# First batch loaded alone in three pieces, last FFN by tiles, a new order of calls on every engine

## The diff under test

The first sequence is loaded by one queue in three pieces (two tiles, one, one), and that queue waits for all three before it issues the first weight; before, its two halves went out on two queues and the weight followed at once. The constants are split: the identity goes first, the masks after the last sequence. Statistics of the first sequence are taken piece by piece, and its norm is 3 tiles on VectorE and 1 on ScalarE, where it was 2 and 2. On VectorE, `mix_high` of eleven chunks is now computed from PSUM again, where ScalarE copied it. The last pass makes its value product tile by tile, with the odd tiles in `ps_d`, and its gate, addition and store follow tile by tile. The tables of which engine does what, the table of PSUM and the order of calls on all four engines are new throughout. `warm(29)` is `warm(25)`.

```diff
-NORM_BY = ["dve", "act", "act", "dve", "act", "act", "act", "act", "dve", "act", "act", "dve", "act", "act", "dve", "act"]
+NORM_BY = ["dve", "dve", "act", "act", "act", "act", "dve", "dve", "act", "dve", "act", "dve", "act", "dve"]
+MIX_HIGH_BY = {"k": ["act", "act", "act", "act", "dve", "act", "dve", "act", "dve", "act", "act", "act", "dve", "act", "act", "dve"],
+               "r": ["act", "act", "act", "dve", "dve", "act", "dve", "act", "dve", "act", "act", "act", "act", "act", "dve", "dve"]}
-ADD_BY = ["dve", "dve", "pool", "pool", "pool", "dve", "dve", "pool", "dve", "dve", "dve", "dve", "dve", "pool", "dve", "dve", "dve"]
+ADD_BY = ["pool", "dve", "pool", "pool", "pool", "dve", "dve", "dve", "pool", "pool", "pool", "dve", "pool", "pool", "pool", "pool", "dve", "dve"]
...
-    PARTS = [HALVES] * (2 * B - 1) + [[HALVES[0], slice(T - 2, T - 1), slice(T - 1, T)]]
+    FIRST = [slice(0, 2), slice(2, 3), slice(3, 4)]
+    PARTS = [HALVES] * (2 * B - 1) + [[slice(t, t + 1) for t in range(T)]]
...
+        def value(q, tiles):
+            alone = q == LAST and tiles.start % 2 == 1
+            return tok(ps_d if alone else PSUM["v", q][0])[:, tiles, :]
...
-            load_x(sp, 0, 0)
+            for p, part in enumerate(FIRST):
+                sp.dma_start(res[0][:, part, :], x_t[0][:, part, :]).then_inc(x_first_in[p].sem, 16)
+            for p in range(len(FIRST)):
+                sp.wait_ge(*x_first_in[p].at(0))
             load_weight("fk", f_wk, raw["fk"])
             load_x(sp, 1, 0); load_x(sp, 1, 1)
...
-                tokens_high(ps, WH["fv"], WL["fv"], act_h[q % 2], TILES[h])
+                if q < LAST:
+                    tokens_high(ps, WH["fv"], WL["fv"], act_h[q % 2], TILES[h])
+                    return
+                tile = act_h[q % 2][:, :, h * P:(h + 1) * P]
+                product(value(q, PARTS[q][h])[:, 0, :], [(tile[:, c, :], w[:, c, :]) for c in range(N) for w in (WH["fv"], WL["fv"])],
+                        stop=False)
...
-            warm(29)
-            pe.wait_ge(constants_in.sem, 16)
+            warm(25)
+            pe.wait_ge(ident_in.sem, 16)
...
-            v_low(6, 0); v_low(6, 1); r_high(7, 0); r_high(7, 1); r_low(7); v_high(7, 0); v_low(7, 0); v_high(7, 1)
-            v_low(7, 1)
+            v_low(6, 0); v_high(6, 1); v_low(6, 1); r_high(7, 1); r_low(7); v_high(7, 0); v_low(7, 0); v_high(7, 1)
+            v_low(7, 1); v_high(7, 2); v_low(7, 2); v_high(7, 3); v_low(7, 3)
...
-            load_x(act, 0, 1)
-            for dst, src, done in ((mu[:, :, :], mu_in, mu_in_done), (constants[:, :], masks, constants_in)):
+            for dst, src, done in ((ident, masks[:, 0:P], ident_in), (mu[:, :, :], mu_in, mu_in_done)):
                 act.dma_start(dst, src).then_inc(done.sem, 16)
...
+            def first_stats(p):
+                dve.wait_ge(*x_first_in[p].at(0))
+                for t in range(T)[FIRST[p]]:
+                    dve.bn_stats(stats_of["1", 0][:, t, :], res[0][:, t, :]).then_inc(stat["1"].sem, 1)
+                dve.wait_ge(*stat["1"].at(0, FIRST[p].stop))
+                for t in range(T)[FIRST[p]]:
+                    dve.bn_aggr(mean_var["1", 0][:, t, :], stats_of["1", 0][:, t, :]).then_inc(moment["1"].sem, 1)
...
+            def mix_high(q, j, c):
+                i, s = "kr".index(j), q % 2
+                turned = chan(PSUM["turn_f", q][0])
+                dve.wait_ge(*scaled[j].at(q, c + 1))
+                if q >= 2:
+                    dve.wait_ge(*(k_done if j == "k" else r_done).at(q - 2))
+                dve.tensor_scalar(mix_h[s][j][:, c, 0:1], turned[:, c, 0:1], mu[:, i, c:c + 1], None, ALU.mult)
+                dve.scalar_tensor_tensor(out=mix_h[s][j][:, c, 1:S], in0=turned[:, c, 0:S - 1],
+                                         scalar=one_minus_mu[:, i, c:c + 1], in1=mix[s][j][:, c, 1:S],
+                                         op0=ALU.mult, op1=ALU.add).then_inc(mixed_h[j]["dve"].sem, 1)
...
-            stats("1", 0, 0); stats("1", 0, 1); moments("1", 0); one_less_mu(); normalize_f(0, 0); stats("1", 1, 0)
+            first_stats(0); first_stats(1); first_stats(2); moments("1", 0); one_less_mu(); normalize_first()
...
-            act_low(dve, 7); apply_gate(6, 1); add_ffn(dve, 6, 0); apply_gate(7, 0); add_ffn(dve, 7, 0)
-            apply_gate(7, 1); apply_gate(7, 2); add_ffn(dve, 7, 1); add_ffn(dve, 7, 2)
+            act_low(dve, 7); apply_gate(6, 0); apply_gate(6, 1); apply_gate(7, 0); apply_gate(7, 1)
+            apply_gate(7, 2); add_ffn(dve, 7, 2); apply_gate(7, 3); add_ffn(dve, 7, 3)
```

More of the change, by code:

```diff
@@ L158, in macaron @@
         x_in = [signal(f"x_in{b}", 16) for b in range(2 * B)]
+        x_first_in = [signal(f"x_first_in{p}", 16) for p in range(3)]
         x_stored = signal("x_stored", 16)
@@ L171, in macaron @@
         zf_made = {e: signal(f"zf_made_{e}", T // 2) for e in ("dve", "act")}
+        z_first_made = {e: signal(f"z_first_made_{e}") for e in ("dve", "act")}
         za_made = {e: signal(f"za_made_{e}", T // 2) for e in ("dve", "act")}
@@ L175, in macaron @@
         mixed = {j: signal(f"mixed_{j}", N) for j in "kr"}
-        mixed_h = {j: signal(f"mixed_{j}_h", N) for j in "kr"}
+        mixed_h = {j: {e: signal(f"mixed_{j}_h_{e}") for e in ("dve", "act")} for j in "kr"}
         mixed_l = {j: {e: signal(f"mixed_{j}_l_{e}") for e in ("dve", "pool")} for j in "kr"}
@@ L204, in macaron @@
         PSUM = {
[L205 to L216, removed]
@@ L217, in macaron @@
-            ("turn_f", 5): (ps_b, heads_t_made.at(2)), ("r", 4): (ps_a, x2_made.at(1)),
-            ("o", 2): (ps_c, zt_l_made.at(3)), ("k", 5): (ps_c, x2_made.at(2)),
-            ("heads", 3): (ps_a, gate_made.at(4)), ("turn_f", 6): (ps_b, mixed["r"].at(5)),
+            ("turn_f", 0): (ps_a, None), ("k", 0): (ps_c, None), ("turn_f", 1): (ps_b, None),
+            ("r", 0): (ps_a, mixed["r"].at(0)), ("v", 0): (ps_c, relu_made.at(0)), ("k", 1): (ps_a, gate_made.at(0)),
+            ("r", 1): (ps_b, mixed["r"].at(1)), ("turn_f", 2): (ps_a, relu_made.at(1)),
@@ new lines, in macaron @@
+            ("v", 1): (ps_c, gated.at(0)), ("turn_a", 0): (ps_b, gate_made.at(1)), ("k", 2): (ps_c, gated.at(1)),
+            ("turn_f", 3): (ps_b, zt_l_made.at(0)), ("r", 2): (ps_a, mixed["r"].at(2)),
+            ("heads", 0): (ps_c, relu_made.at(2)), ("v", 2): (ps_a, gate_made.at(2)),
+            ("o", 0): (ps_b, mixed["r"].at(3)), ("k", 3): (ps_a, gated.at(2)), ("r", 3): (ps_c, heads_t_made.at(0)),
+            ("turn_a", 1): (ps_b, x2_made.at(0)), ("turn_f", 4): (ps_a, relu_made.at(3)),
@@ new lines, in macaron @@
+            ("heads", 1): (ps_c, gate_made.at(3)), ("v", 3): (ps_b, zt_l_made.at(1)),
+            ("k", 4): (ps_c, heads_t_made.at(1)), ("o", 1): (ps_a, mixed["r"].at(4)),
+            ("turn_a", 2): (ps_b, gated.at(3)), ("heads", 2): (ps_a, x2_made.at(1)),
+            ("turn_a", 3): (ps_c, relu_made.at(4)), ("turn_f", 5): (ps_a, heads_t_made.at(2)),
+            ("r", 4): (ps_b, zt_l_made.at(2)), ("o", 2): (ps_c, zt_l_made.at(3)), ("k", 5): (ps_c, x2_made.at(2)),
+            ("heads", 3): (ps_a, mixed["r"].at(5)), ("turn_f", 6): (ps_b, gate_made.at(4)),
@@ L220, in macaron @@
             ("o", 3): (ps_a, heads_t_made.at(3)), ("r", 5): (ps_c, relu_made.at(5)), ("v", 4): (ps_a, x2_made.at(3)),
-            ("v", 5): (ps_c, gate_made.at(5)), ("turn_f", 7): (ps_b, mixed["r"].at(6)),
-            ("k", 6): (ps_a, gated.at(4)), ("k", 7): (ps_c, gated.at(5)), ("r", 6): (ps_a, relu_made.at(6)),
-            ("v", 6): (ps_b, mixed["r"].at(7)), ("r", 7): (ps_a, gate_made.at(6)), ("v", 7): (ps_c, relu_made.at(7)),
+            ("v", 5): (ps_c, gate_made.at(5)), ("turn_f", 7): (ps_a, gated.at(4)),
@@ L224, in macaron @@
+            ("k", 6): (ps_b, mixed["r"].at(6)), ("k", 7): (ps_c, gated.at(5)), ("r", 6): (ps_b, relu_made.at(6)),
+            ("r", 7): (ps_c, relu_made.at(7)), ("v", 6): (ps_a, mixed["r"].at(7)), ("v", 7): (ps_b, gate_made.at(6)),
         }
         block = ctx.enter_context(nc.Block())
+        LAST = 2 * B - 1
+        def value(q, tiles):
+            alone = q == LAST and tiles.start % 2 == 1
+            return tok(ps_d if alone else PSUM["v", q][0])[:, tiles, :]
         def pass_of(n, b):
@@ L234, in mix_low @@
             s = q % 2
-            eng.wait_ge(*mixed_h[j].at(q))
+            eng.wait_ge(*mixed[j].at(q))
+            for c in range(N):
+                eng.wait_ge(*shared_at(mixed_h[j], MIX_HIGH_BY[j], N * q + c))
             eng.tensor_tensor(mix_l[s][j][:, :, :], mix[s][j][:, :, :], mix_h[s][j][:, :, :].bitcast(F32),
@@ L346, in product, with first_at @@
                 return done
+            def first_at(tiles):
+                return z_first_made["dve"].at(tiles - 1) if tiles < T else z_first_made["act"].at(0)
             def turn_f(q, c):
@@ L384, in v_high @@
                 pe.wait_ge(*w_low_made["fv"].at(0))
-                tokens_high(ps, WH["fv"], WL["fv"], act_h[q % 2], TILES[h])
```

(85 more changed lines are left out.)

155 lines of the change are left out of this document (63 added, 92 removed).

## What the kernel has to compute

```python
def ffn(x, W_r, W_k, W_v, mu_r, mu_k):           # x: (32, 512, 256), weights 256 x 256
    x_prev = concatenate([zeros, x[:, :-1, :]], axis=1)
    xr = mu_r * x + (1 - mu_r) * x_prev
    xk = mu_k * x + (1 - mu_k) * x_prev
    r = sigmoid(xr @ W_r)
    return r * (square(relu(xk @ W_k)) @ W_v)
def attn(x, Wq, Wk, Wv, Wo, bo):                  # q, k, v: (n, 16 heads, 512, 16)
    energy = einsum('nahd,nbhd->nab', q, k)      # 16 x 16 for each sequence
    out = einsum('nab,nbsd->nasd', softmax(energy / sqrt(16), axis=2), v)
    return out.reshape(N, S, 256) @ Wo + bo
x = x + 0.5 * ffn(layernorm(x))
x = x + attn(layernorm(x))
x = x + 0.5 * ffn(layernorm(x))
```

## The kernel as it stood

| | |
|---|---|
| median of 3 runs | 152.05 us (151.5 to 153.39) |
| the profiled execution | 151.54 us, its span 150.0 us on the slowest core |
| spans of the 8 cores | 146.9 to 150.0 us |
| TensorE busy | 141.0 us (94%), 1038 matmuls |
| VectorE, ScalarE, GpSimd busy | 120.7 (80%), 101.1 (67%), 65.8 us (44%) |
| granted TensorE clock | 0.9 or more in all 40 slices of the span |
| DMA | 4.20 MB read, 2.10 MB written |

### Its profile

How to read it: one execution, slowest core, us unless ns; L and a number is a source line. 1 busy time by engine, 2 the same in 40 slices (tenths; PEclk the granted TensorE clock), 3 DMA queues, 4 the chain that set the end, 5 groups by cost and what they waited for, 6 DMA issues and landing times.

```text
span 150.0 us, 3621 instructions; the slowest of 8 cores (146.9 to 150.0 us)
## 1 busy us (share of the span) xinstructions
PE 141.0 (94%) x1038; PEld 132.2 (88%) x1038; DVE 120.7 (80%) x276; ACT 101.1 (67%) x173; POOL 65.8 (44%) x61
## 2 busy tenths in 40 slices
PE   6967899999999999989999999999999999999990
PEld 6957589899979999979999998999988999889990
DVE  0169999998985979996988989789887799988674
ACT  2127999999895996205993167694587977799520
POOL 1052768574575660983309637900063603700040
PEclk9999999999999999999999999999999999999999
DMA  2999500000000000000000000000000000007015
GB/s 66 220 339 308 184 11 2 0 4 0 0 2 0 4 2 0 2 4 0 0 4 0 0 2 4 0 0 0 4 2 0 0 7 0 0 26 258 0 70 210
DMA packets 5825, 6.52 MB, mean 43 GB/s; under 512 B 560, under 2 KB 4912, under 8 KB 5808
## 3 DMA queue, kind: packets, MB, share of 16 engines
q1 hardware_dynamic: 5248, 5.90, 12.5%
q10 hardware_dynamic: 560, 0.40, 1.2%
HBM read 4.20 MB, written 2.10 MB: 42 GB/s over the span
## 4 chain that ended last, share of the span: by engine, by line
PE 82%; ACT 4%; DMA 4%; DVE 4%; issue 3%; POOL 1%; DVEq 0%; ACTq 0%; POOLq 0%
PE ps_c L330 12%; PE ps_a L330 11%; PE ps_d L344 8%; PE ps_d L400 7%; PE ps_c L338 6%; PE ps_a L338 6%; PE ps_c L315 5%; PE ps_b L307 4%; DMA res<-in_x 4%; PE ps_b L330 4%; PE ps_a L466 3%; PE ps_b L338 3%; PE ps_c L321 2%; PE ps_a L307 2%; PE ps_b L315 2%
## 5 line engine op out<-in xcount | busy, mean ns | idle before, releaser
L274 POOL TENSOR_TENSOR res<-res,gate 128x512 f32<-128x512 f32 x5 | 7.1, 1421 | 21.1 <-DVE gate L728 21.1
L682 DVE BATCH_NORM_STATS2 stats<-res 128x6 f32<-128x256 f32 x32 | 11.4, 411 | 5.9 <-DMA res<-in_x 5.8
L856 POOL TENSOR_SCALAR neg_mean<-mean_var 128x4 f32<-128x4 f32 x8 | 1.9, 232 | 29.4 <-DVE mean_var L688 29.4
L528 ACT ACTIVATE z_f<-res,shift,rstd 128x256 f32<-128x256 f32 x22 | 11.8, 596 | 2.6 <-POOL shift L862 2.6
L236 POOL TENSOR_TENSOR mix0r_l<-mix0r,mix0r_h 128x1024 fp32r<-128x1024 f32 x4 | 10.0, 2506 | 3.9 <-ACT mix0r_h L564 3.9
L489 PE MATMUL ps_d<-blank 128*128 128x128 f32 x74 | 10.1, 304 | 1.4 <-POOL blank L864 1.4
L400 PE MATMUL ps_d<-z_a 128*128 128x256 f32 (+1 forms) x64 | 11.3, 329 | 0.1
L400 PEld LDWEIGHTS ps_d<-z_a 128*128 128x128 f32 x64 | 10.0, 190 | 1.4 <-issue 0.5
L489 PEld LDWEIGHTS ps_d<-blank 128*128 128x128 f32 x74 | 9.9, 219 | 1.4 <-issue 1.4
L266 POOL TENSOR_TENSOR res<-res,bo_all 128x1024 f32<-128x1024 f32 x4 | 9.5, 2384 | 2.8 <-ACT z_a L528 2.8
L243 DVE TENSOR_TENSOR act_l<-act_k,act_h 128x1024 fp32r<-128x1024 f32 x8 | 9.7, 1214 | 1.3 <-ACT act_k L582 1.3
(11 more groups left out here) (219 smaller groups left out, 508.5 us busy)
## 6 DMA issues: line engine op xcount, KB each, us to landing
res<-in_x SPq DMA_DIRECT2D x7, 256.0 KB, 7.7
out<-res SPq DMA_DIRECT2D x7, 256.0 KB, 2.7
res<-in_x ACTq DMA_DIRECT2D x1, 256.0 KB, 6.2
w_fk<-in_f_wk SPq DMA_DIRECT2D x1, 256.0 KB, 6.6
w_fr<-in_f_wr SPq DMA_DIRECT2D x1, 256.0 KB, 8.5
w_fv<-in_f_wv SPq DMA_DIRECT2D x1, 256.0 KB, 8.0
w_k<-in_wk SPq DMA_DIRECT2D x1, 256.0 KB, 8.1
wq_d<-in_wq SPq DMA_DIRECT2D x1, 256.0 KB, 8.9
```

The costliest lines, as they stand in the source:

```text
L274: eng.tensor_tensor(stream, stream, gate[q % 2][:, part, :], ALU.add).then_inc(added[ADD_BY[2 * q + h]].sem, 1)
L528: act.activation(z[:, t, :], res[b][:, t, :], ACT.Identity, scale=rstd[n, b][:, t:t + 1], bias=shift[n, b][:, t:t + 1]).then_inc(made.sem, 1)
L682: dve.bn_stats(stats_of[n, b][:, t, :], res[b][:, t, :]).then_inc(stat[n].sem, 1)
```

## A guess before measuring

TensorE was taken as the bound, busy 126.60 of 127.42 us in the middle, with gains only at the ends. Sum: 152.05 - 2.6 (head) - 0.3 (tail) + 0.2 (new waits) = 149.3 us, range 147.8 to 151.0.

## Timing with the edit

The edit cost 1.8% of the run time.

The changed kernel takes 154.75 us (4 runs, 154.5 to 155.0) where the kernel before takes 151.93 (4 runs, 151.5 to 153.39): ratio 1.0175, 95% interval 1.0142 to 1.0209. It is slower by 2.8 us; 149.3 was forecast, with a range of 147.8 to 151.0. The profiled execution took 154.5 us, its span is 152.9 us. Ratios leave out one run of the kernel before, on the chip of the first four experiments, in which six cores had a granted clock of 0.76 and the time was 175.15 us.

A forecast was written before the change was run, and what follows sets the result against it.

The forecast's parts named there:

- +0.2 us for new waits: In TensorE's long middle: a new call order wins back at most 0.8 us, may add waits; +0.2 us counted.
- The head: From first transfer to first transposes: first batch loaded alone, stats under the transfer, third norm tile on VectorE; about -2.6 us.
- 5.1 was estimated from 220 GB/s: First batch's transfer in the head: its last piece lands near 5.1 us, 1.8 us sooner than 6.89.
- The condition put beside the sum: In the head: -2.6 us if VectorE, with mixes and norms in a row until the first receptance product, keeps that lead.
- the loads that start later: Loads after the first batch: they start about 1 us later, with no cost counted.
- The tail: After the last product: one gate and one addition left, -0.7; GpSimd adds the two tiles before; -0.3 us counted.
- The rival that was named: VectorE and ScalarE lose the head's lead, weights arrive late, middle waits add 1.5 us: 153 us; no separate chance given.

The follow-up runs named there:

- the first four experiments: Each against the changed kernel: bias addition moved on GpSimd, 155.43 us; six blank products, 153.9; loads issued together, 155.07; bias addition moved plus blank products, 155.28.

## Review

### Why the prediction was wrong

**The main cause: VectorE held by GpSimd in the middle, where the forecast had +0.2 us for new waits.** The middle is the stretch from the second sequence's transposes to TensorE's last product. The forecast took it as full (0.8 us idle in 127.4) and let the new order add 0.2 us of waits. On the profiled core it took 2.6 us more, almost all of the 2.8 us by which the kernel is slower. The largest part is one hold. At 51 us of the profiled core a norm tile of VectorE takes 2.49 us instead of 0.40, until GpSimd's bias addition of 2.39 us ends, and TensorE waits 1.4 us for the operation behind it. A kernel in which that addition was cut to one corner (most of sequence 0's bias left out), with six blank products on TensorE against the half clock of the next paragraph, had no long hold of VectorE on four cores, and these needed 127.7 to 127.8 us for the middle. With the blank products alone it was 129.2 to 129.6, so the hold is worth about 1.7 us; the kernel before needs 127.0 to 127.4. The other four cores of the cut kernel's run met a hold on the next pair, of VectorE's `heads_t_l` and GpSimd's `mix1k_l`, and needed 130.4 to 130.5. The Trainium skill, page "SBUF — State Buffer", section "SBUF: two separate sides", says that VectorE, for some of its operations (those with two SBUF inputs among them), and GpSimd share a port pair as an exclusive lock, which whoever starts first keeps for the whole instruction. The traces agree, for norms (2.49 us against 0.40) as for subtractions of two SBUF operands (3.45 against 1.21). The change raised GpSimd's busy time from 65.8 to 79.0 us and VectorE's from 120.7 to 126.8, in part because each was held by the other more often. The forecast had no term for operations of the two engines that meet, and read the balance of engines by their busy shares alone.

**The half clock, which the forecast did not have.** Between its first key product and the second sequence's transposes TensorE now stands idle twice, 0.5 to 1.3 us and then 1.1 us, where it had one gap of 0.2 to 0.4. On five of eight cores the granted clock then falls from 1.0 to 0.5 of full (1.2 GHz) for 3.4 us, between 18 and 24 us. Filling the gaps with six blank products kept the clock at full, and the time was 153.9 us instead of 154.75. In the changed kernel itself the five cores with the half clock need 130.0 to 130.6 us for the middle, the three without it 129.1 to 129.6. A head that delivers its first product early and its second late is so paid for twice.

**The head: -2.6 us forecast, -0.2 measured.** Its first steps held in direction. The transfer of the first sequence ended at 5.97 us instead of 6.89; 5.1 was estimated from 220 GB/s, a rate seen with more transfers in flight, and from 3.75 us to its landing the DMA now moved 138. Its transposes began at 9.20 instead of 11.03. The forecast had read 12.30 as their beginning; in the old trace one product ran at 11.03 and the other seven from 12.30, behind a norm tile that GpSimd held. To the end of these transposes the lead was indeed 2.6 us (10.77 instead of 13.37). The condition put beside the sum, that VectorE keeps the lead, is the step of the head that failed: the second sequence's transposes began at 18.60 us instead of 18.79. From one to the other the new order needs 8.1 to 9.4 us over the cores, the old one 6.5 to 7.8, because VectorE has the four norm tiles of sequence 1 in a row behind all four mixes, one of them held by GpSimd for 0.6 us on the profiled core, and its second half of statistics between the mixes. With the order of before put back on VectorE and ScalarE there (one half of sequence 1's norm on ScalarE again), and the loads issued together, the stretch was 6.3 to 6.8 us, and the second transposes began at 15.9 to 16.7. Issuing the loads together alone left them at 17.7 to 18.7 and the time at 155.07 us. So the order lost the lead, and on most cores not the transfers. The profiled core is the exception: the loads that start later, for which the forecast counted no cost, left its VectorE idle for 0.74 us before the second half of sequence 1's statistics, and it needed 9.4 us where the other seven needed 8.1 to 8.7. And loading the first sequence alone was not what made it early, since without the queue's wait its transposes began at 9.3 to 10.1 us. There is one more error in this term. It took the head of the profiled, slowest core as that of all. In the kernel before, the second transposes begin at 16.1 us on the earliest core and 19.0 on the latest; with the change at 17.8 to 18.6. Cores 0, 2 and 5 began theirs 1.7 us later than before.

**The tail: -0.3 us forecast, +0.5 measured.** Of the two gates and two additions behind the last product only one pair was to be left, for -0.7, of which the forecast kept -0.3. But gate and addition wait for each other, 0.53 us a step, and a tile's products take 0.72, so the pair of the tile before still runs: VectorE ended 1.40 us after TensorE instead of 1.53. The last store ended 2.84 us after its issue on the profiled core, instead of 2.07; over the cores that is 2.09 to 2.86 us where it was 2.05 to 2.11, and the whole tail, from TensorE's last product to the end, is 3.55 to 4.33 us where it was 3.75 to 3.81. Why the store takes longer was not tried.

**The rival that was named came true.** The forecast's own case for the other side said that VectorE and ScalarE give the lead back while weights arrive late, and that the order adds 1.5 us of waits, for 153 us. The lead was given back and the waits came, with the half clock and the tail on top. A weight did come late, since ScalarE waited 1.50 us for `w_fv` on the profiled core, but with the loads issued together the second transposes were no sooner. The rival named no hold by GpSimd. The forecast's range ended at 151.0, below this 153. The evidence against so narrow a range was in the old trace: ScalarE and VectorE were nearly full right after the first transposes, and VectorE had been held there too, a norm tile for 1.36 us beside a GpSimd subtraction, and an addition that takes 0.67 alone for 2.85. The kernel before, core 7, VectorE and then GpSimd:

```profile
61.65 2.85 DVE L274 TENSOR_TENSOR res<-res,gate 128x512 f32<-128x512 f32 x1
```

```profile
61.56 2.39 POOL L236 TENSOR_TENSOR mix1k_l<-mix1k,mix1k_h 128x1024 fp32r<-128x1024 f32 x1
```

What stays open: the further 0.4 us of the middle, the longer last store, and whether the order of before in the head would pay at full clock (the kernel that had it fell to 0.81 of the clock, for a reason not found, and took 163.22 us).

### What to carry to other kernels

- When a new order of calls moves work onto VectorE or GpSimd, look in the old trace for operations that took several times their usual length, and see what the other engine ran then. Moving one operation may only move the hold: with the blank products in both, each of two swaps that took the 1.4 us wait away brought longer ones and made the kernel slower (153.9 to 155.28 us with the bias addition later on GpSimd, 153.9 to 155.75 with the low part of `mixed_v` earlier on VectorE).
- A lead at the first product is worth nothing until the second sequence's operands keep it. Read the distance between the two on every core, not on the slowest alone.

### What the runs showed of the hardware

- Which engine starts first decides who is held, at 0.04 us: the same two instructions (VectorE's `heads_t_l` and GpSimd's `mix1k_l`) gave 1.21 and 3.44 us, or 3.45 and 2.40 us, on two cores of one run, and spans of 149.8 and 153.0 us. Seven of its eight cores follow that rule; on the eighth, where the records start 0.02 us apart, the engine with the earlier record was the one held. GpSimd is held too: a `rstd` of 1.0 us took 2.02 beside a VectorE subtraction.
- With the old order back in the head, the granted clock fell from 1.0 to 0.81 of full at 57 us and stayed there for 102 us on all eight cores, after 41 us in which TensorE was busy for 38.3; the kernel before, busy for 126.6 of 127.4 us, kept the full clock. The kernel took 163.22 us. This level lies between 1.2 and 2.4 GHz. The Trainium skill, page "TensorE: Matmul & The Clock Gate", section "Seeing it yourself", knows a third state of 13/16 of the clock from a current limit that takes a whole die; the level in the trace agrees (0.8125), while in four of six runs two cores of a die kept their clock. With the bias addition moved, the four cores of one die had the same level for about 4 us from 56.5 us on.
